# Upper-layer products and joined weights moved to the end of the TensorE slot and into the bank of the transposes

## What was changed

Fills are written into the bank of the transposes. They stand behind the values in the slot, and both halves of a joined weight stand together. The wait for `fill_read` moves from the next slot's query product to the next slot's transposes; ahead of a fill TensorE waits for the copy of queries and keys of the same slot instead of the rotary products of the slot before. VectorE reads the fill from `b_t`; the copy of the joined weights signals `fill_read` itself, and the semaphore `wvo_ready` and a memset that followed it are gone.

```diff
@@ -244,7 +244,7 @@
         wq_in = [sem(f"wq_in{i}") for i in range(2)]
         wv_in = sem("wv_in"); rows_in = sem("rows_in"); w1_in = sem("w1_in"); w2_in = [sem(f"w2_in{i}") for i in range(2)]
         wq_high = sem("wq_high"); wq_ready = sem("wq_ready"); w1_high = sem("w1_high"); w1_ready = sem("w1_ready")
-        wvo_half = sem("wvo_half"); scores_half = sem("scores_half"); wvo_ready = sem("wvo_ready"); tab_ready = sem("tab_ready")
+        wvo_half = sem("wvo_half"); scores_half = sem("scores_half"); tab_ready = sem("tab_ready")
 
         xT_full = sem("xT_full"); xT_high = sem("xT_high"); xT_low = sem("xT_low")
         qk_done = sem("qk_done"); squared = sem("squared"); rotprod_done = sem("rotprod_done"); rot_added = sem("rot_added")
@@ -332,7 +332,7 @@
                 l = layer_at(m, WVLOAD_AT)
                 if l is not None and h * LAYERS + l + 1 < ALL_LAYERS:
                     L = h * LAYERS + l
-                    sp.wait_ge(wvo_ready, GROUPS * (L + 1))
+                    sp.wait_ge(fill_read, FILL[h, LAYER * l + WVO_AT + GROUPS - 1])
                     load_wv(L + 1)
                 l = layer_at(m, ROWS_AT)
                 if l is not None and h * LAYERS + l + 1 < ALL_LAYERS:
@@ -485,8 +485,6 @@
                         pe.wait_ge(wq_ready, q + 1)
                     if n >= 2:
                         pe.wait_ge(rotprod_done, N(n) - 1)
-                    if m > FIRST and has_fill(h, m - 1):
-                        pe.wait_ge(fill_read, FILL[h, m - 1])
                     mm(QK2[:, n % 2, :], XTH[:, T % 2, :], WQH[:, q % WQ_RING, :], start=True, stop=False)
                     mm(QK2[:, n % 2, :], XTH[:, T % 2, :], WQL[:, q % WQ_RING, :], start=False, stop=False)
                     mm(QK2[:, n % 2, :], XTL[:, T % 2, :], WQH[:, q % WQ_RING, :], start=False, stop=True).then_inc(qk_done, 1)
@@ -528,15 +526,15 @@
                     pe.wait_ge(rot_ready, N(s) + 1)
                     if s >= 1:
                         pe.wait_ge(qkT_ready, N(s))
+                    if m > FIRST and has_fill(h, m - 1):
+                        pe.wait_ge(fill_read, FILL[h, m - 1])
                     for i in range(4):
                         last = tr(TPS_[:, i * P:(i + 1) * P], QKR[:, s % QKR_RING, i * P:(i + 1) * P], IDF[:, :])
                     last.then_inc(rotT_done, 1)
 
-                bank = QK2[:, (m + 1) % 2, :]
-
                 def bank_free():
-                    if slot_active(m - 1):
-                        pe.wait_ge(rotprod_done, N(m - 1) + 1)
+                    if slot_active(m - LAG_T):
+                        pe.wait_ge(qkT_ready, N(m - LAG_T) + 1)
                     elif FILL[h, m] > 1:
                         pe.wait_ge(fill_read, FILL[h, m] - 1)
 
@@ -547,7 +545,7 @@
                     dims = slice(DH * hh, DH * hh + DH)
                     for pr in range(2):
                         q, i = 2 * g + pr, 2 * hh + pr
-                        last = mm(bank[:, i * P:(i + 1) * P], WVT[dims, q, :], WO[dims, q, :], start=True, stop=True, skip_group_check=True)
+                        last = mm(TPS_[:, i * P:(i + 1) * P], WVT[dims, q, :], WO[dims, q, :], start=True, stop=True, skip_group_check=True)
                     return last
 
                 def score(s, hh, pr, w):
@@ -614,6 +612,19 @@
                     if wi[1] == 0:
                         pe.wait_ge(wv_in, 32 * (h * LAYERS + wi[0] + 1))
                     joined(0).then_inc(wvo_half, 1)
+                s = m - LAG_V
+                if slot_active(s):
+                    l, T, g = s // LAYER, s // GROUPS, s % GROUPS
+                    if s >= 1:
+                        pe.wait_ge(v_ready, N(s))
+                    if s % LAYER < GROUPS:
+                        pe.wait_ge(fill_read, FILL[h, LAYER * l + WVO_AT + g])
+                    for w in range(WINS):
+                        for i in range(GH):
+                            last = mm(VPS[i * WIN:(i + 1) * WIN, w * P:(w + 1) * P], XTF[:, T % XTF_RING, w * WIN:(w + 1) * WIN], WVO[:, i, g, :],
+                                      start=True, stop=True, skip_group_check=True)
+                    last.then_inc(v_done, 1)
+
                 u = up_item(m)
                 if u is not None:
                     bank_free()
@@ -624,22 +635,9 @@
                         if b % CT == 0:
                             pe.wait_ge(w1_ready, 4 * (B // CT + 1))
                     wh, wl = [w[:, part, k * P:(k + 1) * P] for w in (W1H, W1L)]
-                    mm(bank, wh, XNH[:, :], start=True, stop=False)
-                    mm(bank, wh, XNL[:, :], start=False, stop=False)
-                    mm(bank, wl, XNH[:, :], start=False, stop=True).then_inc(fill_done, 1)
-
-                s = m - LAG_V
-                if slot_active(s):
-                    l, T, g = s // LAYER, s // GROUPS, s % GROUPS
-                    if s >= 1:
-                        pe.wait_ge(v_ready, N(s))
-                    if s % LAYER < GROUPS:
-                        pe.wait_ge(wvo_ready, GROUPS * (h * LAYERS + l) + g + 1)
-                    for w in range(WINS):
-                        for i in range(GH):
-                            last = mm(VPS[i * WIN:(i + 1) * WIN, w * P:(w + 1) * P], XTF[:, T % XTF_RING, w * WIN:(w + 1) * WIN], WVO[:, i, g, :],
-                                      start=True, stop=True, skip_group_check=True)
-                    last.then_inc(v_done, 1)
+                    mm(TPS_[:, :], wh, XNH[:, :], start=True, stop=False)
+                    mm(TPS_[:, :], wh, XNL[:, :], start=False, stop=False)
+                    mm(TPS_[:, :], wl, XNH[:, :], start=False, stop=True).then_inc(fill_done, 1)
 
                 if wi is not None:
                     pe.wait_ge(wvo_half, GROUPS * (h * LAYERS + wi[0]) + wi[1] + 1)
@@ -930,7 +928,7 @@
                     b, k, part = u
                     l = b // CT
                     dve.wait_ge(fill_done, FILL[h, m])
-                    made, bias = QK2[:, (m + 1) % 2, :], B1[:, k, l, part:part + 1]
+                    made, bias = TPS_[:, :], B1[:, k, l, part:part + 1]
                     if part:
                         dve.tensor_scalar(GS[:, k, :], made, bias, None, ALU.add).then_inc(fill_read, 1)
                     else:
@@ -941,9 +939,7 @@
                 if wi is not None:
                     l, g = wi
                     dve.wait_ge(fill_done, FILL[h, m])
-                    dve.tensor_copy(WVO[:, :, g, :], QK2[:, (m + 1) % 2, :].rearrange("p (i c) -> p i c", i=GH)).then_inc(wvo_ready, 1)
-                    dve.wait_ge(wvo_ready, GROUPS * (h * LAYERS + l) + g + 1)
-                    dve.memset(GRS[:, 0, 1:2], 0.0).then_inc(fill_read, 1)
+                    dve.tensor_copy(WVO[:, :, g, :], TPS_[:, :].rearrange("p (i c) -> p i c", i=GH)).then_inc(fill_read, 1)
 
                 s = m - LAG_SUM
                 if slot_active(s):
```

## What the kernel has to compute

```python
def attn_layer(x, Wqkv, qs, ksc, Wo):
    q, k, v = (sh(t) for t in jnp.split(x @ Wqkv, 3, -1))
    q, k = l2norm(q) * qs, l2norm(k) * ksc
    q = q * cos * scale + rotate_half(q) * sin * scale
    k = k * cos * inv + rotate_half(k) * sin * inv
    out = local_attention(q, k, v)
    return out.transpose(0, 2, 1, 3).reshape(b, n, INNER) @ Wo

def ffn_layer(x, g, bln, W1, b1, W2, b2):
    xn = (x - mu) / jnp.sqrt(var + 1e-05) * g + bln
    a, gate = jnp.split(xn @ W1 + b1, 2, -1)
    return a * jax.nn.gelu(gate, approximate=False) @ W2 + b2

for i in range(6):
    x = attn_layer(shift_tokens(x), ...) + x
    x = ffn_layer(shift_tokens(x), ...) + x
```

## Where the time went without the edit

| what | value |
| --- | --- |
| time, median of 3 (lowest to highest) | 3787.86 us (3782.53 to 3793.29) |
| the profiled execution: time, span | 3789.99 us, 3788.2 us |
| granted TensorE clock, mean | 0.982 |
| busy: TensorE, VectorE, ScalarE, GpSimd | 91%, 77%, 75%, 63% |
| chain that ended last: TensorE, ScalarE, issue, GpSimd, VectorE | 43%, 27%, 13%, 10%, 7% |
| L627 first product of an upper-layer fill, x288 | 146.9 us busy, 102.8 us idle before |
| L490 first query and key product, x768 | 385.4 us busy, 87.4 us idle before |
| L640 products of the values, x24576 | 834.3 us busy |
| L584 mask ahead of the scores, x768 | 146.5 us busy, 58.6 us idle before |

### Its profile

How to read it: one execution, slowest core, us unless ns; L and a number is a source line. 1 busy time by engine, 2 the same in 40 slices (tenths; PEclk the granted TensorE clock), 3 DMA queues, 4 the chain that set the end, 5 groups by cost and what they waited for, 6 DMA issues and landing times.

```text
span 3788.2 us, 175227 instructions
## 1 busy us (share of the span) xinstructions
PE 3439.1 (91%) x72227; PEld 2588.7 (68%) x72227; DVE 2933.5 (77%) x8369; ACT 2828.0 (75%) x10178; POOL 2373.4 (63%) x3082
## 2 busy tenths in 40 slices
PE   5999999999999999998768999999999999998997
PEld 4776776776777777776446776777776776776774
DVE  6887887887887887786457887887887887887883
ACT  3887887887887887787226887787887887877884
POOL 5775775675675676674006766765765765765662
PEclk9999999999999999999789999999999999999998
DMA  3001001000100100100001001001001001000000
GB/s 84 17 14 28 16 10 31 18 12 23 26 10 20 28 13 20 27 13 9 3 6 37 10 16 29 13 17 28 16 16 28 17 16 27 17 16 10 11 10 16
DMA packets 167544, 73.28 MB, mean 19 GB/s; under 512 B 117720, under 2 KB 164320, under 8 KB 166752
## 3 DMA queue, kind: packets, MB, share of 16 engines
q1 hardware_dynamic: 166752, 62.07, 6.6%
HBM read 35.81 MB, written 1.05 MB: 10 GB/s over the span
## 4 chain that ended last, share of the span: by engine, by line
PE 43%; ACT 27%; issue 13%; POOL 10%; DVE 7%; DMA 0%; SPq 0%; POOLq 0%; DVEq 0%; ACTq 0%
ACT PR L732 13%; PE b_v L640 9%; PE b_out L603 5%; PE b_s L564 5%; POOL QKR L415 4%; PE b_t L532 3%; PE b_qk L490 3%; ACT SQ L741 3%; PE b_pt L518 2%; PE b_qk L627 2%; PE b_s L584 2%; ACT VR L716 2%; ACT GS L785 2%; PE b_qk L492 2%; PE b_qk L491 2%
## 5 line engine op out<-in xcount | busy, mean ns | idle before, releaser
L732 ACT ACTIVATE PR<-b_s,BIAS,RN 128x64 f32<-128x64 f32 x3072 | 1214.9, 426 | 57.6 <-DVE BIAS L873 45.3
L415 POOL TENSOR_TENSOR QKR<-QKC,QKS 128x512 f32<-128x512 f32 x768 | 985.2, 1283 | 15.3 <-DVE QKS L891 12.4
L716 ACT ACTIVATE VR<-b_v 128x512 f32<-128x512 f32 x768 | 479.6, 624 | 584.9 <-PE b_v L640 584.3
L640 PE MATMUL b_v<-WVO,XTF 128*32 128x128 f32 x24576 | 834.3, 275 | 6.5 <-ACT VR L716 3.6
L409 POOL TENSOR_TENSOR PR<-PR,RSUM 128x256 f32<-128x256 f32 x768 | 475.0, 618 | 474.1 <-DVE RSUM L953 473.6
L640 PEld LDWEIGHTS b_v<-WVO,XTF 128*32 128x32 f32 x24576 | 650.1, 110 | 132.4 <-issue 101.2
L732 ACT ACTIVATION_READ_ACCUMULATOR PR<-b_s,BIAS,RN 128x1 f32 x3072 | 698.2, 227 | 0.0
L426 POOL TENSOR_TENSOR XTL<-XTF,XTH 128x128 fp32r<-128x128 f32 x192 | 88.2, 459 | 843.2 <-ACT XTH L768 733.4
L889 DVE TENSOR_TENSOR QKC<-b_qk,TABC 128x512 f32<-128x512 f32 x768 | 527.2, 686 | 80.7 <-ACT SQ L741 57.4
L741 ACT ACTIVATE SQ<-b_qk 128x512 f32<-128x512 f32 x768 | 485.5, 632 | 76.5 <-PE b_qk L492 76.4
L920 DVE TENSOR_REDUCE SS<-SQ 128x8 f32<-128x512 f32 x768 | 517.7, 674 | 0.0
(11 more groups left out here) (140 smaller groups left out, 6053.2 us busy)
## 6 DMA issues: line engine op xcount, KB each, us to landing
WQR<-wqkv SPq DMA_DIRECT2D x48, 256.0 KB, 3.1
XSA<-X SPq DMA_DIRECT2D x384, 32.0 KB
XSA<-X SPq DMA_DIRECT2D x384, 31.8 KB
WVT<-wvt SPq DMA_DIRECT2D x12, 512.0 KB, 4.4
WO<-wo SPq DMA_DIRECT2D x12, 512.0 KB, 5.5
XSA<-X SPq DMA_DIRECT2D x336, 0.2 KB
W<-w SPq DMA_DIRECT2D x12, 341.0 KB, 3.3
W<-w SPq DMA_DIRECT2D x12, 128.0 KB
```

The source lines that it names most:

```text
L415: pool.tensor_tensor(QKR[:, n % QKR_RING, :], QKC[:, n % 2, :], QKS[:, n % 2, :], ALU.add).then_inc(rot_added, 1)
L640: last = mm(VPS[i * WIN:(i + 1) * WIN, w * P:(w + 1) * P], XTF[:, T % XTF_RING, w * WIN:(w + 1) * WIN], WVO[:, i, g, :], start=True, stop= ...
L716: A(VR[:, (s // GROUPS) % 2, s % GROUPS, :], VPS[:, :], ACT.Copy).then_inc(v_ready, 1)
L732: e = A(PR[:, s % 4, :, i, :], S2[:, s % 2, i * KEYS:(i + 1) * KEYS].rearrange("p (a b) -> p a b", a=2), ACT.Exp, bias=BIAS[:, s % 2, i:i ...
```

## A guess before measuring

TensorE was taken to bound most of the kernel (91% busy), handing on in odd slots to a loop through VectorE and ScalarE. Sum: 3788 - 38 (joined weights) + 47 (upper-layer products) = 3797 us, range 3755 to 3832.

## Timing with the edit

The kernel now needs 2.3% more time.

The changed kernel takes 3876.04 us (median of 4 runs, 3865.99 to 3879.86) beside 3786.65 us for the kernel before: a ratio of 1.0226, 95% interval 1.0214 to 1.0239. It is 89 us slower.

The account below looks back on a forecast made before the run.

Parts of the forecast that it names:

- the joined weights: After 48 joined-weight slots the next query product loses its 1.0 us wait, pays 0.2 us: gain about 38 us.
- the upper-layer products: Moved behind the values they end about 1.0 us later; net cost 0.75 us in each of 48 blocks, say 47 us.
- The late bias: In the odd slot VectorE's reading and the bias come 1.0 us later, delaying ScalarE's chain; within the 36 to 58 us cost.
- The slot behind the Gelu: The chain of waits was said to run on ScalarE through the Gelu; no size was given for the slot behind it.
- The rival: Exponentials have slack in most blocks, late bias costs only about 10 us, joined weights' 38 us stands: 3760 us; chance of faster 0.30.

## Afterwards

### Why the prediction was wrong

The forecast was 3797 us, a loss of 9 us made of a gain of 38 at the joined weights and a cost of 47 at the upper-layer products. The measured loss was 89 us. (Slots are counted from the first of a block of 16; an upper-layer product stands in slots 47, 48, 49, 52, 53 and 54.) The main cause has two parts: in the odd slots the upper-layer products stand behind the values and delay the bias of the next exponentials (putting back the three odd ones of the six takes 76 us off), and the product of slot 52 no longer fills TensorE's wait behind the Gelu, after which the clock falls (putting back this one takes 55 us off, and 45 us come off when the wait is filled with work that nobody reads).

**The late bias: right in mechanism, and near the lower end of its size where it was looked at.** The step was that VectorE, in order, reads the product before it makes maximum and bias, so that both come 1.0 us later in an odd slot, and that this runs on through ScalarE to the Gelu. With the joined weights and the product of slot 49 moved the kernel took 3817.1 us, 45 us more than with the joined weights alone (3772.0 us); with the same product in the new bank but at its old place ahead of the values, it took 3768.2 us. In the whole change slots 47 to 51 lost 0.97 us a block, 41 us in the 42 blocks that can be measured so, where 36 to 58 us in 48 blocks were forecast; without the part that the joined weights leave in slot 47 it is some 33 us, or 38 in 48 blocks. ScalarE's wait for the bias rose from 45.3 to 293.7 us. What was left out is slot 53, the third odd one: slot 54 lost 0.35 us a block, 15 us.

**The slot behind the Gelu: left out of the sum, and this is the step that failed.** The prediction followed the delay "through the Gelu" and stopped there; it put what the moved product does in slot 52 itself at nothing. Slot 52 is where ScalarE is still busy with the Gelu, and where TensorE has nothing to do but the upper-layer product: the values need ScalarE's copy of the values before them, the bank of the transposes needs its copy of the keys. Before, the product began 3.7 us into the slot (1106.69 in a slot that opened at 1103.00), ahead of the values. Behind the values and in the bank of the transposes it waits for both copies, 1.90 us and 1.01 us, and TensorE works 4.1 us of 7.0. With the odd products put back ahead of the values, and so no late bias, the 1.90 us stay. At the upper clock that alone hardly shows (slots 52 and 53 take 12.09 us in the 15 such blocks, 11.89 before), in part since in slot 53 TensorE had waited 0.57 us for the exponentials anyway. But in 27 of 42 blocks the granted clock then fell to its lower level, and there the two slots take 13.35 us; over all 42 they lost 1.01 us a block, 42 us. Why it fell in these 27 and not in the other 15 no run shows: in 14 of the 27 the two waits are as long as in the 15. By the Trainium skill, "TensorE: Matmul & The Clock Gate", section "Part 1: The HAM clock gate", the default of the array is 1.2 GHz and activity releases it to 2.4 GHz; the records here have these two levels alone.

**The joined weights: right in kind, twice too large.** The step was that the query product loses its wait of 1.0 us in 48 slots and pays 0.2 us for a second pair of products at once, 38 us. The joined weights alone, moved, gave 20 us (3772.0 against 3791.8 us). What the step put at nothing is that a joined product in the bank of the transposes must wait for the copy of the keys: this took 21.3 us in all, most of it as 1.5 us in the third of a layer's four slots, which became no shorter (6.07 us before, 6.16 after) where the other three gained 0.84 to 1.02 us. The two slots behind them gave another 0.8 us a layer back, 10 us; in the second TensorE waits 0.94 us for the exponentials. Why these come later there was not taken apart; ScalarE's wait for the bias did not grow (45.3 us before, 40.1 with the joined weights moved).

**The rival** was that the late bias has slack and costs only 10 us, 3760 us in all. The 45 us of the one product in slot 49 rule it out. Neither side of the forecast held a case in which the loss was larger than the bias alone.

**What the even slots do.** If the pieces add, 89 us are -20 for the joined weights, +76 for the odd slots, +55 for slot 52 and so about -22 for slots 48 and 54. The gain shows only with the odd ones put back: slot 48 then took 3.80 us, against 4.52 before (0.72 x 42 = 30 us) and 4.65 in the whole change. So the late products of the odd slots also hide what the even ones gain, and part of the 76 us is that. No run moved slot 48 alone, so this is argued and not shown.

### What to carry to other kernels

- Work without a deadline on its own engine can have one on the next. Nobody needs an upper-layer product soon, but the engine that reads it does so in order and ahead of work on which the loop hangs; ask of each moved piece what stands behind its reader.
- A product that can run while the engine would wait is worth more there than anywhere else. Before moving it, look for the slot in which its engine is idle and see what the new place waits for; here putting one place of six back took 55 us off, beside a net loss of 89.
- When slots lengthen by more than their waits, look at the granted clock of the slot, not of the page: the 40 slices of the page were the same before and after, while slot 53 alone had 1.00 in a block where the clock stayed up and 0.76 in one where it fell.

### What the runs showed of the hardware

- The granted clock fell although TensorE stood still for no more than 1.92 us in a piece in slots 47 to 54 of these blocks. In slot 52 of the changed kernel it stood 1.90 us, worked 1.08, stood 1.02 (less where the clock had fallen by then), and was at the lower level in slots 52 and 53 of 27 of 42 blocks; with an unread product put into the wait, 1.48 us idle, 2 us of work and 0.53 us idle, in none of 42; in the kernel before, with 1.50 and 0.39 us idle around 2 us of work, in none of 42 either. The Trainium skill, "TensorE: Matmul & The Clock Gate", section "A second HAM failure mode: psum-queue depth-cycling", tells of a kernel whose short idle times between groups of matmuls made the clock swing, the price being paid between the bursts. This case agrees on the short idle times; the price shows here in the work behind them, as a slot 53 that is busy throughout and takes 6.35 us at a mean clock of 0.76 and 5.03 at 1.00.
- A fall costs a block (slots 47 to 55) 1.9 us with the odd products put back (45.02 against 43.13 us in one trace), and 1.5 us in the whole change (46.64 against 45.17).
- More work made the kernel faster: 38 us of matmuls, read by nobody (42 products of 0.9 us), took 45 us off.
- The kernel with the most time at the lower clock was not the slowest: with the products of the odd slots put back the clock was 0.956 to 0.965 over the runs and the time 3800.6 us; with that of slot 49 and the joined weights alone moved 0.977 to 0.983 and 3817.1 us.
